# A two-layer attention kernel on images: another order of the second layer, and some work moved between the engines

### What does this kernel compute?

```python
x = x + _L0_conv_ref(_gn(x), L0_conv_w_qkv, L0_conv_b_qkv, L0_conv_w_proj, L0_conv_b_proj)
x = x + _L1_conv_ref(_gn(x), L1_conv_Wq, L1_conv_Wkv, L1_conv_Wo, L1_conv_bo)
# first layer, per window
attn = jax.nn.softmax(jnp.einsum('bhwqd,bhwkd->bhwqk', q, k) * scale, axis=-1)
o = jnp.einsum('bhwqk,bhwkd->bhwqd', attn, v)
# second layer
dots = jnp.stack([jnp.einsum('bhdxy,bhdxy->bhxy', q, k_pad[:, :, :, i:i + H, j:j + W]) for i, j in offsets], axis=-1) * SCALE
attn = jax.nn.softmax(dots, axis=-1)
out = sum((attn[:, :, None, :, :, w_idx] * v_pad[:, :, :, i:i + H, j:j + W] for w_idx, (i, j) in enumerate(offsets)))
```

### What does the change do?

In the first layer VectorE spreads the keys of both images, each in one operation over all three slots (before: three operations for image 0 on VectorE, three for image 1 on ScalarE); ScalarE spreads the third slot of the lowered queries; the maxima of image 1 are turned ahead of weighing image 0. In the second layer the scores of both chunks of image 0 come ahead of its values; the projected values are copied once, whole, by ScalarE to a new tile `v1`, and GpSimd copies the two heads' rows from there into `vx1` (the value matmul of the first head writes 64 rows, for which the halo tiles have four more columns, of zeros). VectorE takes one of the four copies of turned weights and the last half of another. The turning of chunk (1, 1) counts per band, the output of image 0 is added last, fewer `keep_awake` matmuls stand in the second layer, and GpSimd starts its fills when the first normalization is done. `bank(0, 1)` takes the place of `bank(0, 3)` in some of them.

```diff
         q1 = both("q1", [INNER, BANDS, TILES, QUERIES])
-        halo = both("halo", [C, BANDS, TILES, KEYS])
+        halo = both("halo", [C, BANDS, TILES, WIN])
         kx1 = both("kx1", [INNER, HEADS_UP, PW, PW])
+        v1 = both("v1", [KEY_ROWS, BANDS, TILES, ROW_GROUPS, D1])
         vx1 = both("vx1", [128, BANDS, TILES, ROW_GROUPS, WIDE])
 ...
         scored, top0_done, top0_turned = sems("scored"), sems("top0_done"), sems("top0_turned")
-        qa_done, qx_done = sems("qa_done"), sems("qx_done")
+        qa_done, qx_done, qx_last_done = sems("qa_done"), sems("qx_done"), sems("qx_last_done")
         rescored, p0_done, outs0_full = sems("rescored"), sems("p0_done"), sems("outs0_full")
 ...
         q1_done, k1_done, v1_done = sems("q1_done"), sems("k1_done"), sems("v1_done")
-        halo_done = sems("halo_done")
+        halo_done, v1_copied, pt1_first_done = sems("halo_done"), sems("v1_copied"), sems("pt1_first_done")
         scored1, top1_done, less1_done, p1_done = sems("scored1"), sems("top1_done"), sems("less1_done"), sems("p1_done")
 ...
-        DVE_FILLS, POOL_CONST, POOL_TOP, POOL_EDGE = 5, 2, 3, 15
+        DVE_FILLS, POOL_CONST, POOL_TOP, POOL_EDGE = 5, 2, 3, 17
         GROUP, PLACES0 = 4, 3
 ...
                         r, c = corner(s, t)
-                        pool.tensor_copy(halo[i][:, s, t:t + 2, :].rearrange("c t (a b) -> c t a b", a=HR),
+                        pool.tensor_copy(halo[i][:, s, t:t + 2, 0:KEYS].rearrange("c t (a b) -> c t a b", a=HR),
                                          moving(xh1[i][:, r, c:c + HC], [[TR * PW, 2], [PW, HR], [1, HC]])).then_inc(halo_done[i], 1)
 ...
+            def own_values1(i):
+                pool.wait_ge(halo_done[1], 2 * BANDS)
+                pool.wait_ge(v1_copied[i], 1)
+                for e in range(HEADS_UP):
+                    rows, at = slice(WIN * e, WIN * e + KEYS), e * (D1 + 1)
+                    pool.tensor_copy(vx1[i][rows, :, :, :, at:at + D1].rearrange("p s t g d -> p (s t g) d"),
+                                     v1[i][rows, :, :, :, :].rearrange("p s t g d -> p (s t g) d")).then_inc(v1_done[i], 1)
 ...
-            pool.wait_ge(kx_done[0], 1)
+            pool.wait_ge(xhat[0][1], 1)
             for i in range(MINE):
 ...
                 pool.memset(p1[i][:, :, :, :, :].rearrange("p c g s (e k) -> p (c g s e) k", e=HEADS_UP)[:, :, KEYS:WIN], 0.0).then_inc(pool_fills, 1)
+                pool.memset(halo[i][:, :, :, KEYS:WIN], 0.0).then_inc(pool_fills, 1)
             pool.wait_ge(place_in, 32)
 ...
             pool.tensor_copy(far[:, :], pen_s[:, :]).then_inc(far_done, 1)
-            pool.wait_ge(pool_fills, POOL_TOP + 4 * MINE)
+            pool.wait_ge(pool_fills, POOL_TOP + 5 * MINE)
             for i in range(MINE):
 ...
             halos(1)
+            own_values1(0)
+            own_values1(1)
 ...
-            def spread_keys0(i):
-                act.wait_ge(slot_done, 1)
-                act.wait_ge(k_full[0][i], 1)
-                for s in range(SLOTS):
-                    ins = act.activation(kx[i][:, s, :], keys_bank(i), ACT.Copy, scale=slot[:, s:s + 1])
-                ins.then_inc(kx_done[i], 1)
 ...
+            def last_queries0(i, pw):
+                px = slice(pw * 128, (pw + 1) * 128)
+                act.wait_ge(qa_done[i], pw + 1)
+                act.activation(qx[i][:, SLOTS - 1, px], qa[i][:, px], ACT.Copy, scale=slot[:, SLOTS - 1:SLOTS]).then_inc(qx_last_done[i], 1)
 ...
             def values1(i):
-                act.wait_ge(pool_fills, POOL_EDGE)
                 act.wait_ge(v_full[1][i], 1)
-                for e in range(HEADS_UP):
-                    rows, at = slice(WIN * e, WIN * e + KEYS), e * (D1 + 1)
-                    ins = act.activation(vx1[i][rows, :, :, :, at:at + D1].rearrange("p s t g d -> p (s t g) d"),
-                                         values_bank1(i)[rows, :].rearrange("p (u d) -> p u d", d=D1), ACT.Copy)
-                ins.then_inc(v1_done[i], 1)
+                act.activation(v1[i][:, :, :, :, :].rearrange("p s t g d -> p (s t g d)"), values_bank1(i)[0:KEY_ROWS, :], ACT.Copy).then_inc(v1_copied[i], 1)
 ...
             def copy_turned1(i, c):
-                act.wait_ge(p1_turned[i], c + 1)
+                act.wait_ge(p1_turned[i], BANDS * (c + 1))
                 act.activation(pt1[i][:, c, :, :, :].rearrange("p s g q -> p s (g q)"), two_banks1(i, c)[0:KEY_ROWS, :, 0:PIX], ACT.Copy).then_inc(pt1_done[i], 1)
 ...
+            def copy_turned_first1():
+                act.wait_ge(p1_turned[1], BANDS * (CHUNKS - 1) + 1)
+                act.activation(pt1[1][:, 1, 0, :, :].rearrange("p g q -> p (g q)"), two_banks1(1, 1)[0:KEY_ROWS, 0, 0:PIX], ACT.Copy).then_inc(pt1_first_done[1], 1)
 ...
             queries0(1)
-            spread_keys0(1)
             keys0(0)
 ...
             values0(1)
+            last_queries0(0, 0)
+            last_queries0(0, 1)
             exponentials0(0, 0)
             exponentials0(0, 1)
+            last_queries0(1, 0)
+            last_queries0(1, 1)
             copy_on0(0, 0)
 ...
             exponentials1(0, 1)
+            values1(1)
             exponentials1(1, 0)
 ...
             exponentials1(1, 1)
-            values1(1)
-            copy_turned1(1, 0)
-            copy_turned1(1, 1)
+            copy_turned_first1()
             copy_on1(0)
 ...
                 dve.wait_ge(k_full[0][i], 1)
-                for s in range(SLOTS):
-                    ins = dve.tensor_scalar(kx[i][:, s, :], keys_bank(i), slot[:, s:s + 1], None, ALU.mult)
-                ins.then_inc(kx_done[i], 1)
+                dve.tensor_tensor(kx[i][:, :, :], keys_bank(i).unsqueeze(1).broadcast_to([128, SLOTS, PIX]),
+                                  slot[:, :].unsqueeze(2).broadcast_to([128, SLOTS, PIX]), ALU.mult).then_inc(kx_done[i], 1)
 ...
                 dve.wait_ge(qa_done[i], pw + 1)
-                for s in range(SLOTS):
+                for s in range(SLOTS - 1):
                     ins = dve.tensor_scalar(qx[i][:, s, px], qa[i][:, px], slot[:, s:s + 1], None, ALU.mult)
 ...
+            def copy_turned1(i, c):
+                dve.wait_ge(p1_turned[i], BANDS * (c + 1))
+                dve.tensor_copy(pt1[i][:, c, :, :, :].rearrange("p s g q -> p s (g q)"), two_banks1(i, c)[0:KEY_ROWS, :, 0:PIX]).then_inc(pt1_done[i], 1)
 ...
+            def copy_turned_last1():
+                dve.wait_ge(p1_turned[1], BANDS * CHUNKS)
+                dve.tensor_copy(pt1[1][:, 1, 1, :, :].rearrange("p g q -> p (g q)"), two_banks1(1, 1)[0:KEY_ROWS, 1, 0:PIX]).then_inc(pt1_done[1], 1)
 ...
             spread_keys0(0)
+            spread_keys0(1)
             maxima0(0, 0)
 ...
             lowered1(0, 0)
+            maxima1(0, 1)
             keys1(1)
-            maxima1(0, 1)
             lowered1(0, 1)
 ...
             lowered1(1, 1)
+            copy_turned1(1, 0)
             divide1(0)
-            residual1(0)
+            copy_turned_last1()
             divide1(1, 0)
             divide1(1, 1)
+            residual1(0)
             residual1(1, 0)
 ...
                 pe.wait_ge(qx_done[i], pw + 1)
+                pe.wait_ge(qx_last_done[i], pw + 1)
                 for w in range(2):
 ...
                 if (i, c) == (1, 0):
-                    pe.wait_ge(v1_done[0], 1)
+                    pe.wait_ge(v1_copied[0], 1)
                 if (i, c) == (1, 1):
 ...
                         for e in range(HEADS_UP):
-                            at = (s * TILES + t) * n
-                            ins = mm(values_bank1(i)[WIN * e:WIN * e + KEYS, at:at + n], halo[i][:, s, t, :], wv[:, e])
 ...
+                            at, keys = (s * TILES + t) * n, (WIN, KEYS)[e]
+                            ins = mm(values_bank1(i)[WIN * e:WIN * e + keys, at:at + n], halo[i][:, s, t, 0:keys], wv[:, e])
                 ins.then_inc(v_full[1][i], 1)
 ...
                         ins = pe.transpose(two_banks1(i, c)[0:KEY_ROWS, s, g * 128:(g + 1) * 128], p1[i][:, c, g, s, 0:KEY_ROWS], const["ident"])
-                ins.then_inc(p1_turned[i], 1)
+                    ins.then_inc(p1_turned[i], 1)
 ...
             def weigh1(i, c):
-                pe.wait_ge(v1_done[i], 1)
-                pe.wait_ge(pt1_done[i], c + 1)
+                pe.wait_ge(v1_done[i], HEADS_UP)
                 if i == 1:
 ...
                 for s in range(BANDS):
+                    if (i, c, s) == (1, 1, 0):
+                        pe.wait_ge(pt1_first_done[1], 1)
+                    else:
+                        pe.wait_ge(pt1_done[i], c + 1)
                     for g in range(2):
 ...
             rescore0(0, 1)
+            turn_maxima0(1, 0)
             weigh0(0, 0)
-            turn_maxima0(1, 0)
+            turn_maxima0(1, 1)
             weigh0(0, 1)
-            turn_maxima0(1, 1)
             rescore0(1, 0)
 ...
             turn_att0(1, 1)
-            keep_awake(1, bank(0, 3))
+            exclude1(0, 0)
             project_out0(1, 0)
```

(25 more changed lines are left out.)

### What did one profiled run look like?

How to read it: one execution, slowest core, us unless ns; L and a number is a source line. 1 busy time by engine, 2 the same in 40 slices (tenths; PEclk the granted TensorE clock), 3 DMA queues, 4 the chain that set the end, 5 groups by cost and what they waited for, 6 DMA issues and landing times.

```text
span 47.9 us, 1702 instructions; the slowest of 8 cores (45.7 to 47.9 us)
## 1 busy us (share of the span) xinstructions
PE 40.7 (85%) x721; PEld 27.6 (58%) x725; DVE 27.0 (56%) x85; ACT 19.9 (42%) x47; POOL 11.9 (25%) x38
## 2 busy tenths in 40 slices
PE   2993599999949999989999999999999969597900
PEld 1320653884837769846888466867659946363500
DVE  1831328082799994990794972574979505047220
ACT  0929700038990291044712020069374199800400
POOL 4396035007999300000002451361000000000000
PEclk9999999999999999999999999999999999999995
DMA  0395800000000000000000000000000000002011
GB/s 0 61 205 54 265 17 0 0 0 0 14 0 0 0 0 0 14 0 0 7 0 14 0 0 0 0 0 0 0 14 0 0 0 14 0 0 78 4 48 42
DMA packets 1255, 1.02 MB, mean 21 GB/s; under 512 B 384, under 2 KB 1248, under 8 KB 1248
## 3 DMA queue, kind: packets, MB, share of 16 engines
q1 hardware_dynamic: 1104, 0.82, 8.2%
q10 hardware_dynamic: 144, 0.10, 0.7%
HBM read 0.72 MB, written 0.20 MB: 19 GB/s over the span
## 4 chain that ended last, share of the span: by engine, by line
PE 64%; DVE 12%; DMA 7%; ACT 6%; issue 4%; SPq 1%; DVEq 0%
PE ps L590 59%; DMA xin<-in_x 7%; DVE top L464 4%; DVE qx L474 3%; PE ps L741 2%; ACT pt L374 2%; ACT vx L363 2%; ACT p L369 1%; DVE att L516 1%; DVE qa L471 1%; PE ps L676 1%; DVE stats L426 1%; SPq L242 1%; DVE y L524 1%; DVE inv L514 1%
## 5 line engine op out<-in xcount | busy, mean ns | idle before, releaser
L590 PE MATMUL ps<-const-bfloat16-1.0 128*128 128x512 bf16 x27 | 10.4, 498 | 1.2 <-PEq L898 0.9
L262 POOL TENSOR_TENSOR rs<-mv,power 96x1 f32<-96x1 f32 x4 | 2.2, 549 | 13.8 <-DVE mv L436 13.8
L590 PEld LDWEIGHTS ps<-const-bfloat16-1.0 128*128 128x128 bf16 x31 | 3.4, 123 | 3.7 <-issue 3.3
L464 DVE TENSOR_REDUCE top<-ps 128x6 f32<-128x384 f32 x8 | 3.9, 554 | 1.2 <-PE ps L590 1.2
L590 PE MATMUL ps<-kx,q 32*32 32x120 f32 (+1 forms) x192 | 4.4, 289 | 0.0
L348 ACT ACTIVATE p<-ps 128x768 f32<-128x768 f32 x4 | 3.2, 804 | 2.1 <-PE ps L590 2.0
L590 PE MATMUL ps<-qx,k 32*64 32x192 f32 x64 | 3.5, 332 | 0.3 <-DVE qx L474 0.2
L590 PEld LDWEIGHTS ps<-stats,group 97*96 97x96 f32 x18 | 2.2, 200 | 2.5 <-issue 2.4
L590 PEld LDWEIGHTS ps<-vx,p 128*64 128x64 f32 x96 | 3.2, 137 | 0.8 <-issue 0.6
L590 PE MATMUL ps<-vx,p 128*64 128x18 f32 x96 | 3.5, 212 | 0.1
L590 PEld LDWEIGHTS ps<-kx,q 32*32 32x32 f32 (+1 forms) x192 | 2.7, 112 | 1.5 <-issue 1.5
(11 more groups left out here) (79 smaller groups left out, 71.4 us busy)
## 6 DMA issues: line engine op xcount, KB each, us to landing
late_s<-in_late SPq DMA_DIRECT2D x1, 241.0 KB, 4.7
xin<-in_x SPq DMA_DIRECT2D x2, 96.0 KB, 2.9
next_s<-in_next SPq DMA_DIRECT2D x1, 162.0 KB, 4.5
early_s<-in_early ACTq DMA_DIRECT2D x1, 98.0 KB, 2.7
out_dram<-y SPq DMA_DIRECT2D x1, 96.0 KB, 1.7
out_dram<-y SPq DMA_DIRECT2D x2, 48.0 KB, 1.7
hot_s<-in_hot SPq DMA_DIRECT2D x1, 4.0 KB, 3.9
pen_s<-in_pen SPq DMA_DIRECT2D x1, 7.5 KB, 4.1
```

The source lines that it names most:

```text
L262: pool.tensor_tensor(rs[layer][i][:, :], mv[layer][i][:, 1:2], power[:, :], ALU.pow).then_inc(rstd[layer][i], 1)
L464: ins = dve.tensor_reduce(top0[:, i, pw, w, :, D0:SLOTS * HEAD_ROWS:HEAD_ROWS], s, AX.X, ALU.max)
L590: return pe.matmul(out_, lhsT, rhs, start=start, stop=stop)
```

### How long did it take before?

| | before |
|---|---|
| time, median of 3 runs | 50.78 us (50.32 to 51.46) |
| profiled execution: time, span of the slowest core | 50.65 us, 47.9 us |
| spans of the 8 cores | 45.7 to 47.9 us |
| granted TensorE clock, cores | 0.989 to 1.000 |
| busy PE, weight load | 40.7 us (85%), 27.6 us |
| busy DVE, ACT, POOL | 27.0 us (56%), 19.9 us (42%), 11.9 us (25%) |
| chain that ended last | PE 64%, DVE 12%, DMA 7%, ACT 6%, issue 4% |

### Did it help?

Run time went down by 9.3%.

The changed kernel took 46.23 us (median of 4, 45.57 to 47.28), beside 50.94 us before (median of 4, 50.32 to 51.46). The ratio is 0.907, with a 95% interval of 0.877 to 0.937: faster by 4.7 us, where 2.8 us were forecast. Medians here are of all executions, ratios and their intervals only of the undisturbed ones, in which no group of cores was slowed. The profiled execution took 47.28 us with a span of 45.3 us on its slowest core; the other seven cores' spans were 41.8 to 44.1 us.

What follows compares the result with a forecast made beforehand. Long chains on one engine or another bound it, so only what moves a stage's last wait counts. 0.3 + 0.3 + 2.6 - 0.4 = 2.8 us saved gave 48.0 us, 8 times in 10 between 47.0 and 49.6 us.

Steps and rivals of the forecast that it cites:

- the wait in the second layer: Second layer, before the last weighing: ScalarE's 1.22 us on values and 1.09 us on two turned copies hold it up.
- Keys of the first layer in one operation: First layer, VectorE: image 0's keys spread in about 1.0 us instead of 1.27, so scores start 0.3 us earlier.
- Maxima ahead of weighing: First layer: turning image 1's maxima earlier ends VectorE's 0.65 us wait; counted as 0.3 us, TensorE being nearly busy.
- Second layer: Second layer: last exponential ends near 38.2 instead of 39.28, last weighing near 40.7 instead of 43.34; 2.6 us gained.
- 0.4 us given back: Image 0's output added among the last steps, and GpSimd's value copies ending just before needed, cost about 0.4 us.
- The rival, a fall of the clock: Second layer: fewer fillers drop TensorE to 1.2 GHz, costing 3 to 6 us; held unlikely, 0.06 for slower by over 2%.

### Why was the prediction wrong?

The main cause of the gain lies in the second layer, whose stretch from the normalization of image 0 to the last weighing of image 1 fell from 16.11 to 13.16 us. TensorE's list is the bound there (busy for 12.86 of the 13.16 us), and two things were taken off it: eight matmuls that only fill idle time (put back, they cost 1.14 us in this stretch and 0.22 in the tail), and a wait of the last weighing behind image 0's output projection (put back, 1.15 us). It pays in full only because ScalarE's copies of the values were halved, with GpSimd doing the rest: with ScalarE doing them all, the changed kernel's stretch is 1.83 us longer on cores at full clock, TensorE waits for ScalarE twice (0.90 and 1.05 us), and some cores lose their clock as well. These amounts overlap, as their sum of 4.1 us in the stretch is more than 2.95. The values' part by itself, in the kernel before, shortened the stretch by 0.22 us. The fillers and the projection's place were not tried by themselves in the kernel before, nor were ScalarE's long copies of image 1's values in the changed kernel at their old place behind the last exponential, so how the gain divides between the parts stays open.

The step that failed is the wait in the second layer. The prediction took it that the last weighing waits for ScalarE, which copies values (1.22 us) and turned weights (1.09 us) ahead of it, and that VectorE, with both chunks of image 0 scored early, brings the last exponential forward. With VectorE's copies and the early scoring undone in the changed kernel, the stretch was not 1 us longer but 0.17 us shorter. The kernel before already shows that ScalarE's copies were not the last wait: the turned weights are ready at 41.50 us on core 6, and the last weighing starts at 42.87. What lies between stands in TensorE's own list, from the timeline of that core:

```profile
41.11 0.47 PE L590 MATMUL ps<-vx,pt 124*32 124x34 f32 x32 [0.30 <-issue]
41.38 0.39 ACT L379 ACTIVATE on<-ps 128x256 f32<-128x256 f32 x1
...
41.83 0.68 PE L590 MATMUL ps<-on,late_s 128*96 128x128 f32 x4 [0.25 <-ACT on L379]
...
42.34 0.60 PE L590 MATMUL ps<-const-bfloat16-1.0 128*128 128x512 bf16 x2
```

First comes the other weighing, then image 0's output projection, which waits for ScalarE's next copy (`on`), then two fillers. Behind the last exponential the gain was 1.57 us; there the projection put back costs 1.15 and the fillers put back 0.43, which makes 1.58.

Point by point:

- **Keys of the first layer in one operation, 0.3 us predicted.** The operation was as sized, 0.96 us instead of 1.27. But the scores start behind TensorE's own projections and a filler: from the start of that operation to the scores it is 1.41 us before and 1.33 after, on cores at full clock. The gain was 0.08 us.
- **Maxima ahead of weighing, 0.3 us predicted.** The whole first layer's stretch gained 0.72 us. With the maxima's place undone it lost 0.42, so this term was 1.4 times as large as predicted. The other 0.3 us, in which ScalarE's third slot takes part, were not priced at all in the prediction, nor isolated by a run. They are what is left of more: with image 0's two excluding matmul pairs moved out of the stretch it took 14.47 us, 1.1 less than before, so the early exclusions take 0.38 us back.
- **Second layer, 2.6 us predicted, 2.95 measured.** The size was near, the mechanism wrong, as said above, so that the nearness is luck. The last exponential did come earlier, by 1.38 us for my 1.1: with the fillers put back it ends 0.72 us later after the normalization, with the exclusions moved behind the projections 0.59, and with ScalarE's long copies 1.84, while with the early scoring and VectorE's copies undone it ends 0.17 us earlier. From its end to the end of the last weighing I counted 2.5 us, and 2.49 were measured, but the saving in it was not the one that I named. I counted fillers only as a risk to the clock, and never as 0.17 us each of the bounding engine's time.
- **0.4 us given back, predicted; none measured.** GpSimd's last copy of values ended 1.07 us before it was needed, and image 0's last addition fell into a wait of VectorE (the tail is 5.0 us in both kernels). This term is the largest miss of the sum.
- **The rival, a fall of the clock.** It did not happen to the changed kernel: its eight cores were granted 0.99 to 1.00. It can happen all the same: with ScalarE doing all copies of the values, three cores of the profiled execution fell to 1.2 GHz in the second layer, and their stretch took 16.8 to 18.3 us in place of 15.0.

By stretches the gain is 0.08 + 0.72 + 2.95 = 3.75 us, where the sum predicted 2.8; that alone would give 47.2 us, still inside the predicted range. The measured times differ by 4.7 us. The longest spans do by 3.9 (medians 48.05 us of 16 executions before and 44.2 of 4 after), which fits the stretches, as each first stretch is drawn anew. The rest lies outside the spans: time less longest span was 2.6 us (median, 1.9 to 3.4) before, and 1.98 to 2.07 after. The prediction had no term for it; with these 0.6 us the time would be 46.8 us, 0.2 outside the range. It was 1.93 to 2.04 us with the values' part alone as well, which accounts for about half of the 1.3 us by which that kernel was faster. Every changed kernel showed one packet on one of the two instruction queues where the kernel before showed two. Whether that is the cause was not tried; it stays open.

### What carries over to other kernels?

Where one engine's list bounds a stage, look in it for what it does while something else waits: a filler there can cost its full time (0.21 us here, or nothing where TensorE had to wait anyway), and an operation that waits for another engine holds up all that stands behind it, ready or not. Undo the parts one by one and read stretches between fixed instructions: here they resolved 0.05 us where times scattered by 1 us. Where the bounds of several engines lie close together, a part that costs 1.8 us when it is taken out at the end can bring 0.2 us when it is put in alone.

### What did the runs show of the hardware?

**The start of TensorE's fast pace differs by core, by about 7 us.** On core 3 of the changed kernel six fillers of 512 columns, from 4.83 us on, took 1.47 us, and the scores began at 8.79 us:

```profile
4.83 1.47 PE L612 MATMUL ps<-const-bfloat16-1.0 128*128 128x512 bf16 x6
```

On core 1 the same six took 2.72 us (0.43 us each, the pace of 1.2 GHz), the projections went on at half pace until about 11.7 us, and the scores began at 12.29 us (about 1 us of the difference was there before the fillers began):

```profile
6.16 2.72 PE L612 MATMUL ps<-const-bfloat16-1.0 128*128 128x512 bf16 x6
...
8.67 1.06 PE L612 MATMUL ps<-xh,wk 97*128 97x256 f32 x2
9.52 1.06 PE L612 MATMUL ps<-xh,wq 97*128 97x256 f32 x2
10.38 1.06 PE L612 MATMUL ps<-xh,wk 97*128 97x256 f32 x2
```

The granted clock reads 1.00 in the windows of both cores all the same; at the start of a trace the pace of the matmuls is the safer sign. The Trainium skill, "TensorE: Matmul & The Clock Gate", Part 1, says that the slow start is "run-variable" and that the same kernel shows different numbers of slow matmuls in different runs. The trace agrees, for cores of one execution: on one none of the six fillers was slow, on another all six and most of the projections behind them. With eight cores the slowest start counts, so this noise of over 1 us is in every time here.

**A wait of 0.9 us may cost the clock, or not.** In the run with ScalarE doing all copies of values, three of eight cores fell to 1.2 GHz, 1.2 to 1.7 us behind the same wait that left the others at 2.4, and their stretch grew by another 1.8 to 3.3 us. In its five executions it was three to five cores.
